# A two-layer decoder: the linear attention's mix in alternating pairs of column groups, and the last expert's word products in one place

### What is the reference?

```python
def _L1_attn_ref(X, Wq, Wv, q_norm_w, v_norm_w):
    K = X.reshape(B, L, H, d)
    Q = rms_norm_multihead((X @ Wq.T).reshape(B, L, H, d), q_norm_w)
    V = rms_norm_multihead((X @ Wv.T).reshape(B, L, H, d), v_norm_w)
    W = jnp.cumsum(jnp.einsum('blhd,blhe->blhde', K, V), axis=1)
    return jnp.einsum('blhd,blhde->blhe', Q, W).reshape(B, L, D)

def _L1_ffn_ref(x, W1, b1, W2, b2, gate_w, gate_b, temperature):
    gates = (jnp.einsum('bsd,de->bse', x, gate_w) + gate_b) / temperature
    weights, indices = jax.lax.top_k(gates, TOP_K)
    weights = jax.nn.softmax(weights, axis=-1)
    h = jax.nn.gelu(jnp.einsum('bsd,edf->bsef', x, W1) + b1, approximate=False)
    all_out = jnp.einsum('bsef,efd->bsed', h, W2) + b2
    expert_out = jnp.take_along_axis(all_out, indices[..., None], axis=2)
    return jnp.sum(expert_out * weights[..., None], axis=2)

x = x + _L1_attn_ref(_layernorm(x), ...)
x = x + _L1_xattn_ref(_layernorm(x), ctx_1024, mask, ...)
x = x + _L1_ffn_ref(_layernorm(x), ...)
```

### What does the change do?

In the mix the four groups are taken as two pairs, (0, 1) and (3, 2). Within a pair consecutive products go to different column groups. The first pair starts after the second mask, the second pair after the third mask and GpSimd's. For the last expert alone, the 512-column product is given as two products of 256 columns, and all three words add into the bank's first half; VectorE then has one scaled addition for this expert. The products and their operands are otherwise the same.

```diff
-                    for part in range(2):
+                    for part in range(2 if e < E1 - 1 else 1):
                         c.link(V.scalar_tensor_tensor(out=X[:, :], in0=ps[6 + e % 2][0:T, part * D:(part + 1) * D], scalar=share[:, e:e + 1], in1=X[:, :],
                                                       op0=ALU.mult, op1=ALU.add))
...
-                for r, masked, n in ((0, "d_masked", 1), (1, "d_masked", 2), (3, "d_masked_p", 1), (2, "d_masked", 3)):
+                for two, masked, n in (((0, 1), "d_masked", 2), ((3, 2), "d_masked", 3)):
                     pe.wait_ge(s(masked), n)
-                    for k in range(KT):
-                        for e in range(2):
-                            ins = mm(ps[2][32 * r:32 * r + 32, (2 + k) * T:(3 + k) * T], vpad[:, 8 * k + 2 * r + e, :], prob[:, r, 2 * k + e, :], e == 0, e == 1)
+                    if two[0] == 3:
+                        pe.wait_ge(s("d_masked_p"), 1)
+                    for k, e, r in itertools.product(range(KT), range(2), two):
+                        ins = mm(ps[2][32 * r:32 * r + 32, (2 + k) * T:(3 + k) * T], vpad[:, 8 * k + 2 * r + e, :], prob[:, r, 2 * k + e, :], e == 0, e == 1)
                 ins.then_inc(s("d_mixed"), 1)
...
-                        nc.tensor.matmul(at[0:T, :].rearrange("p (w d) -> p w d", w=2), hh[:, e % 2, f, :], both, start=f == 0, stop=False)
-                        ins = nc.tensor.matmul(at[0:T, D:2 * D], hl[:, e % 2, f, :], both[:, 0, :], start=False, stop=f == FT - 1)
+                        if e < E1 - 1:
+                            nc.tensor.matmul(at[0:T, :].rearrange("p (w d) -> p w d", w=2), hh[:, e % 2, f, :], both, start=f == 0, stop=False)
+                            ins = nc.tensor.matmul(at[0:T, D:2 * D], hl[:, e % 2, f, :], both[:, 0, :], start=False, stop=f == FT - 1)
+                        else:
+                            for n in range(2):
+                                nc.tensor.matmul(at[0:T, 0:D], hh[:, e % 2, f, :], both[:, n, :], start=f + n == 0, stop=False)
+                            ins = nc.tensor.matmul(at[0:T, 0:D], hl[:, e % 2, f, :], both[:, 0, :], start=False, stop=f == FT - 1)
                     ins.then_inc(s("f_y"), 1)
```

More of the change, by code:

```diff
@@ L1 @@
+import itertools
 from contextlib import ExitStack
```

### What did one profiled run look like?

One profiled execution on the slowest core, in us unless ns is written; L12 is line 12 of the kernel. 1 busy time (PEld: TensorE's weight loads), 2 busy tenths in 40 slices (PEclk: granted clock), 3 DMA queues, 4 the chain that ended last, 5 costly groups with the idle time before them and its releaser, 6 DMA issues.

```text
span 221.7 us, 5059 instructions; the slowest of 8 cores (206.7 to 221.7 us)
## 1 busy us (share of the span) xinstructions
PE 211.9 (96%) x2101; PEld 177.0 (80%) x2101; DVE 133.1 (60%) x322; ACT 115.6 (52%) x269; POOL 9.3 (4%) x20
## 2 busy tenths in 40 slices
PE   6899799999999999999989999999999999999993
PEld 5796677876988698776869888866798988898882
DVE  2449999577432358766655326654657876577651
ACT  3116897443315460032416267657299966697640
POOL 6000032000000000000200000000000000000000
PEclk9999999999999999999999888888888888888888
DMA  6999999843207555559999974000419999100000
GB/s 104 317 330 337 299 363 340 278 168 133 81 0 286 194 197 178 197 177 304 296 310 352 395 229 171 3 0 0 145 49 287 300 340 365 43 0 3 0 0 21
DMA packets 7301, 42.08 MB, mean 190 GB/s; under 512 B 936, under 2 KB 1536, under 8 KB 2928
## 3 DMA queue, kind: packets, MB, share of 16 engines
q1 hardware_dynamic: 6992, 41.30, 55.9%
q10 hardware_dynamic: 288, 0.48, 0.8%
HBM read 41.66 MB, written 0.11 MB: 188 GB/s over the span
## 4 chain that ended last, share of the span: by engine, by line
PE 84%; DVE 9%; DMA 3%; issue 1%; ACT 0%; SPq 0%; DVEq 0%
PE bank L186 57%; PE bank L1236 8%; PE bank L1237 4%; DMA ring<-w_qk 3%; PE bank L1156 3%; PE bank L188 3%; PE bank L189 3%; PE bank L190 3%; DVE kz L555 2%; PE bank L891 2%; DVE cT L548 1%; DVE split L524 1%; PE bank L849 1%; DVE X L665 1%; PE bank L951 1%
## 5 line engine op out<-in xcount | busy, mean ns | idle before, releaser
L186 PE MATMUL bank<-xT,ring 128*64 128x112 f32 x1008 | 58.4, 281 | 1.2 <-DMA ring<-w_qk 0.9
L186 PEld LDWEIGHTS bank<-xT,ring 128*64 128x64 f32 x1008 | 55.4, 151 | 4.7 <-issue 2.8
L1236 PE MATMUL bank<-split,qz 128*112 128x512 f32 x64 | 26.2, 444 | 0.0
L1237 PE MATMUL bank<-split,hl 128*112 128x256 f32 x64 | 19.3, 302 | 0.0
L469 ACT ACTIVATE hT<-bank,cb_sb 128x112 f32<-128x112 f32 x64 | 17.2, 349 | 0.6 <-PE bank L186 0.5
L186 PE MATMUL bank<-ring,hT 128*64 128x256 f32 (+2 forms) x120 | 17.0, 389 | 0.1
L798 DVE TENSOR_TENSOR hl<-hT,qz 128x448 fp32r<-128x448 f32 x16 | 10.0, 624 | 11.6 <-ACT qz L475 11.6
L1236 PEld LDWEIGHTS bank<-split,qz 128*112 128x112 f32 x64 | 12.9, 201 | 4.5 <-DVE split L791 0.7
L891 PE MATMUL bank<-ident 128*128 128x128 f32 x84 | 13.6, 318 | 1.6 <-POOL ident L232 1.6
L891 PEld LDWEIGHTS bank<-ident 128*128 128x128 f32 x84 | 12.4, 228 | 2.8 <-POOL ident L232 1.6
L756 DVE CUSTOM_DVE_ANT_0 p<-bank,mask_sb 112x375 f32<-112x375 f32 x16 | 8.7, 546 | 8.7 <-PE bank L186 8.5
(11 more groups left out here) (220 smaller groups left out, 356.0 us busy)
## 6 DMA issues: line engine op xcount, KB each, us to landing
ring<-w_e SPq DMA_DIRECT2D x10, 1024.0 KB, 7.9
late<-w_e SPq DMA_DIRECT2D x6, 1024.0 KB, 13.1
ring<-w_gu SPq DMA_DIRECT2D x4, 1024.0 KB, 6.5
ring<-w_f SPq DMA_DIRECT2D x3, 1024.0 KB, 7.0
ring<-w_wq SPq DMA_DIRECT2D x2, 1024.0 KB, 12.1
ring<-w_w SPq DMA_DIRECT2D x2, 1024.0 KB, 16.5
ring<-w_dn SPq DMA_DIRECT2D x4, 512.0 KB, 4.5
ring<-w_qk SPq DMA_DIRECT2D x2, 512.0 KB, 7.7
```

The source lines that it names most:

```text
L186: return nc.tensor.matmul(o, left, right, start=start, stop=stop)
L1236: nc.tensor.matmul(at[0:T, :].rearrange("p (w d) -> p w d", w=2), hh[:, e % 2, f, :], both, start=f == 0, stop=False)
L1237: ins = nc.tensor.matmul(at[0:T, D:2 * D], hl[:, e % 2, f, :], both[:, 0, :], start=False, stop=f == FT - 1)
```

### How long did it take before?

| what | value |
|---|---|
| time, median of 2 runs | 223.79 us (223.49 to 224.09) |
| profiled execution | 223.53 us, span of its slowest core (core 1) 221.7 us |
| TensorE busy | 211.9 us, 96% of the span |
| VectorE busy | 133.1 us, 60% |
| ScalarE busy | 115.6 us, 52% |
| the chain that ended last | TensorE 84%, VectorE 9%, DMA 3% |
| line 1236, 512-column products | 64, 26.2 us busy, mean 444 ns |
| line 1237, 256-column products | 64, 19.3 us busy, mean 302 ns |
| line 833, scaled additions | 16, 7.7 us busy, mean 483 ns |
| granted TensorE clock, cores 0 to 7 | 0.913, 0.914, 1.000, 0.999, 0.905, 0.907, 1.000, 1.000 |
| spans, cores 0 to 7 | 219.4, 221.7, 206.9, 208.9, 221.5, 219.9, 206.7, 208.8 us |

### What was predicted before the run?

TensorE was taken to bound the kernel, busy 96% of the span and carrying 84% of the last-ending chain. 223.79 us less 0.2 (mix) less 0.5 (last expert) gave 223.1 us, range 222.4 to 224.0.

### What happened to the run time?

The kernel now needs 0.61% less time.

| | before | after |
|---|---|---|
| time, median (range) | 223.76 us (222.88 to 224.40), 24 runs | 222.08 us (221.51 to 223.16), 27 runs |
| ratio of the times | | 0.9939, 95% interval 0.9917 to 0.9961 |
| profiled execution | 223.53 us, longest span 221.7 us | 221.74 us, longest span 220.0 us |
| TensorE busy, slowest core | 211.9 us | 209.5 us |
| start of the two masks to start of the multiply behind the mix, core 1 | 111.60 - 108.92 = 2.68 us | 2.20 us |

The ratio goes by fast runs alone and the medians, 1.68 us apart, by all of them, and the means over cores further down leave out three runs of 236 to 239 us, in which two cores had a mean granted clock of 0.81 to 0.84.

A forecast was written before the change was run, and what follows sets the result against it.

The forecast's parts named there:

- both places: Mix of the linear attention and last expert: both on the chain that ended last, gains 0.2 and 0.5 us.
- The last expert: Last expert's eight steps: three narrow products cost TensorE nothing extra; one scaled addition instead of two saves 0.5 us.
- The way to a slower kernel that it named: Last expert: 24 loads every 0.17 us take 4.1 us instead of 3.2, giving 224.0 us; no separate chance.
- The mix: Mix of the linear attention: alternating column groups gain 0.36 us, the later start costs about 0.15, net 0.2 us.
- the alternation of two column groups: Mix: 32 weight loads at 50 ns take 1.6 us instead of 1.96, 0.36 us less.
- the later start: Mix: the first pair also waits for the second mask, starting about 0.15 us later with the signal.
- the neighbour that the forecast went by: Two column groups alternating with the same 112 moving columns: 16 loads in 0.80 us, 50 ns each.
- The wait: Mix, first pair: second mask there at about 109.49 instead of the start at 109.36, about 0.15 us later.
- that wait: Mix, second pair: the third mask is there at 110.06, before the pair is due, so no cost.

### Why was the prediction partly right: both gains are real, the mix was sized at less than half?

**What bounds the kernel.** The forecast said that both places lie on TensorE's chain and that their gains reach the end. That was right. Over 18 runs of the changed kernel and 20 of the one before, the mean span fell by 0.98 us on cores at full clock, against 1.00 us from the two stretches. Nothing was given back. With the mix alone changed it fell by 0.52 us on such cores, and with the last expert alone by 0.49 us.

**The last expert: right.** It said that three narrow products take as long as one wide and one narrow, and that one addition less is worth 0.5 us. A step took 0.39 us, against 0.40 before, and the distance from the start of the last product to the store fell from 1.53 to 1.01 us. The way to a slower kernel that it named, loads only every 0.17 us, did not come true: they came every 0.13 us, even 24 in a row. With this part alone the median was 223.06 us beside 223.94.

**The mix: the direction right, its size wrong, and this is the step that failed.** It expected 0.36 us from the alternation of two column groups, about 0.15 us lost to the later start, 0.2 us net. The alternation gave 0.77 us: 32 weight loads in 1.19 us instead of 1.96. The later start cost 0.28 us. Net 0.48 us. With the new waits but the groups one after another, the loads took 1.96 us again and the multiply behind the mix came 0.28 us later than before, so the gain is the order's alone.

What the forecast had right was the pace within a pair. The rows are TensorE's products on core 1, all at full clock. First the whole mix and its first 0.38 us (window 109.39:109.77) before, then the first 0.38 us after (108.14:108.52), then the whole mix and its first 0.38 us (109.50:109.88) with all four groups in turn, and last the query projection before, the neighbour that the forecast went by:

```profile
109.40 2.17 PE L186 MATMUL bank<-prob,qsq 112*32 112x112 f32 x32
109.40 0.54 PE L186 MATMUL bank<-prob,qsq 112*32 112x112 f32 x4
...
108.14 0.58 PE L187 MATMUL bank<-prob,qsq 112*32 112x112 f32 x8 [0.35 <-DVE prob L705]
...
109.50 0.97 PE L187 MATMUL bank<-prob,qsq 112*32 112x112 f32 x32 [0.99 <-DVE prob L705]
109.50 0.59 PE L187 MATMUL bank<-prob,qsq 112*32 112x112 f32 x16 [0.99 <-DVE prob L705]
...
104.38 0.99 PE L186 MATMUL bank<-xT,ring 128*64 128x112 f32 x16
```

- In 0.38 us start 4 products of one group, 8 of a pair and 16 of four groups: 95, 48 and 24 ns a product. So each group keeps a pace of 95 ns, and the groups run side by side. A product is recorded with 0.26 us, so the query projection with its two groups comes to (0.99 - 0.26)/15 = 49 ns, and the forecast's 50 ns was a fair pace for a pair.
- What it left out is the border. It said of the kernel before that two groups run side by side at a border, but its 32 x 50 ns = 1.6 us has no border between the first pair and the second. At 48 ns the last product would start 31 x 48 ns = 1.49 us behind the first; the row after, 1.40 us for all 32, gives 1.40 - 0.26 = 1.14 us. So the second pair starts while the first still runs, and this takes 0.35 us off. Before there were three such borders: 31 x 95 ns = 2.95 us against 2.17 - 0.26 = 1.91 us, again 0.35 us each. With four groups in turn there is none: 31 x 24 ns = 0.74 us against 0.97 - 0.26 = 0.71 us. The traces do not name the column group of a product; which runs beside which is worked out from the starts and the program's order.
- The rows of the kernel before would have given it, as an estimate: a pair at 50 ns is one group at 100 ns, 3.2 us for 32 loads, and the 1.96 us in the row leave 1.24 us for three borders, 0.41 us each. Two pairs then take 1.6 - 0.41 = 1.19 us, which is what was measured.
- This trace agrees with the Trainium skill, "TensorEngine Tiling (Array Packing)", Key Properties, by which different tiles can load weights and multiply in parallel. The Trainium skill's "TensorE: Matmul & The Clock Gate", in Part 3 on packing small matmuls, The mechanism, lets a load overlap with products under way only where the row group differs. Here all products used the same 112 rows and only the column group changed, and the pace still fell from 95 to 24 ns, with 0.11 us recorded for each load; the measurement decides.
- The wait was undersized because the forecast took half of the row of two masks for the first of them: 0.57 us, and 0.02 us more for the signal. The two masks overlap, each is recorded with 0.61 us, and the loads began at 0.72 us, 0.11 us behind the mask. The third mask ended at 1.14 us and the second pair's first load came at 1.20 us on core 1, so that wait cost little, as forecast.

**The clock: a term that was looked for and not found.** The clock of most cores falls from 1.00 to 0.81 at about 120 us, behind the mix, and where it falls later the rest is shorter (105.71 us from the multiply behind the mix to the last product with the fall 12.2 us behind the multiply, 106.40 us with 8.4 us). But these stretches were 105.97 to 106.40 us before and 106.03 to 106.32 us after, so no gain of the change by the clock is shown. Cores whose clock fell had spans 1.13 us shorter, which the scatter of single spans does not tell from 1.00 (their means are uncertain by about 0.1 us each).

**What remains open.** The time fell by 1.36 us by the ratio, by 1.68 us by the medians, and by 1.47 and 1.69 us in two later comparisons, all more than the 1.00 us that the two stretches explain. With the mix sized rightly the forecast would have been 222.8 us, still 0.7 us above the measured median of 222.08. Over the later 20 and 18 runs the mean time fell by 1.57 us, 1.31 us of it in the longest span of a run and 0.25 us outside every core's span. The forecast took the time to follow the two stretches one for one, and so put at nothing, without a reason, what lies outside the spans and any further change of the longest one. The 1.31 us is uncertain by about 0.15 us, and why it lies above 1.00 is not shown. The mean distance from the longest span to the device time was 2.06 us before and 1.81 us after, the last expert's part alone had 1.82 us and the mix alone 2.11 us. So the 0.25 us goes with the last expert's part, and no run says how.

**Main cause, outright.** Of the gain, 0.48 us is the mix, where two column groups run side by side all the time instead of only at the borders (2.68 to 2.20 us from the masks to the multiply behind), and 0.52 us is the one addition less behind the last product (1.53 to 1.01 us). The rest, 0.4 to 0.7 us by the ratio and the medians, has no cause that is shown.

### What carries over to other kernels?

Where small products use a part of TensorE's columns, give consecutive products to different column groups, and weigh how many against the waits: four groups in turn ran at 24 ns a product but had to wait for the last mask, and pairs at 48 ns ended 0.24 us sooner. When such an order is sized, pace times count is not enough: count the borders too, where one set of groups starts while the set before still runs (0.35 us each here). Sum words in one place where nothing overlaps the read behind, that is, for the last piece of work; for the earlier experts, whose additions run beside TensorE's next products, it was not tried. Compare the spans of all cores where a change is smaller than the scatter of the slowest one.

### What did the runs show of the hardware that was not expected?

- At full clock and with 112 moving columns, a column group of 32 started a product every 95 ns, whether it ran alone or beside one or three others (48 and 24 ns a product for two and four groups): 4, 8 and 16 products in 0.38 us with one, two and four groups in turn. Two groups of 64 columns in the query projection came to 49 ns a product, the pace of a pair of 32 columns (48 ns).
- Where one group followed another, the next began while products of the one before were still to come; this took about 0.35 us off at each border.
- The place in the program did not set where the clock fell. In the profile after, counted from each core's own start, the cores of the first die began their two masks at 106.95 to 107.91 us, and all four fell between 118.8 and 119.1 us, the one with the earliest masks last. In another run of the same kernel the first die fell at 119.1 to 119.3 us and the second at 121.6 to 121.9 us.
- The device time exceeded the longest span by 1.73 to 1.92 us in the runs with the shorter end, and by 1.74 to 2.88 us in those without it.
